# A transformer stage with query norms, layer-norm scaling and one wide pow on Pool

**Profiler page.** One profiled execution on the slowest core, in us unless ns is written; L12 is line 12 of the kernel. 1 busy time (PEld: TensorE's weight loads), 2 busy tenths in 40 slices (PEclk: granted clock), 3 DMA queues, 4 the chain that ended last, 5 costly groups with the idle time before them and its releaser, 6 DMA issues.

```text
span 790.4 us, 13629 instructions
## 1 busy us (share of the span) xinstructions
PE 660.2 (84%) x4296; PEld 478.1 (60%) x4297; DVE 462.6 (59%) x1012; ACT 397.7 (50%) x1067; POOL 383.7 (49%) x394
## 2 busy tenths in 40 slices
PE   6510399999599999998488899999999999999975
PEld 4410277787366666665255667766767766766664
DVE  3871033333133333321568888888888888888843
ACT  1100122323234444443266777788877777777771
POOL 1777100000252222100557777768777878877833
PEclk9655599999899999998789999999999999999987
DMA  7941423431110000000000000000000000000000
GB/s 261 430 185 47 133 74 101 113 85 62 40 32 15 13 13 14 7 0 2 0 1 1 1 1 2 2 2 1 1 2 2 1 4 8 5 9 8 5 7 18
DMA packets 21949, 33.71 MB, mean 43 GB/s; under 512 B 2949, under 2 KB 16821, under 8 KB 21249
## 3 DMA queue, kind: packets, MB, share of 16 engines
q1 hardware_dynamic: 14464, 26.37, 9.7%
q0 software_dynamic: 2048, 3.96, 1.7%
q10 hardware_dynamic: 5376, 2.62, 1.1%
HBM read 24.79 MB, written 8.39 MB: 42 GB/s over the span
## 4 chain that ended last, share of the span: by engine, by line
PE 21%; DVE 18%; issue 8%; ACT 4%; POOL 2%; DVEq 0%; POOLq 0%; ACTq 0%
PE bank L1061 5%; DVE t L1188 5%; DVE ss L1177 4%; PE bank L993 3%; PE bank L1078 3%; PE bank L974 3%; PE bank L966 3%; PE bank L1071 3%; DVE pa L1164 2%; DVE xh L1171 2%; DVE qkT L1154 2%; DVE t L1186 2%; ACT sq L1089 2%; ACT pa L1133 1%; POOL kn L1258 1%
## 5 line engine op out<-in xcount | busy, mean ns | idle before, releaser
L1133 ACT ACTIVATE pa<-bank,nb,rn 128x128 f32<-128x128 f32 x256 | 113.3, 461 | 26.5 <-DVE nb L1199 26.5
L737 POOL DMA_INDIRECT gy<-ybuf,gidx x32 | 32.4, 1011 | 138.9 <-SPq L722 128.4
L1252 POOL TENSOR_TENSOR rn<-ss,nhalf 128x8 f32<-128x8 f32 x32 | 52.8, 1649 | 66.0 <-DVE ss L1179 64.5
L573 PE MATMUL bank<-xsT,w 128*128 128x384 f32 (+1 forms) x256 | 79.5, 448 | 1.9 <-DMA w<-in_w 1.9
L661 DVE TENSOR_TENSOR h<-sg,bank 128x384 f32<-128x384 f32 (+1 forms) x64 | 31.2, 488 | 76.8 <-ACT sg L618 76.8
L618 ACT ACTIVATE sg<-bank 128x384 f32<-128x384 f32 (+1 forms) x64 | 28.0, 438 | 84.2 <-PE bank L573 82.5
L1061 PE MATMUL bank<-xhT,w 128*128 128x128 f32 x384 | 51.7, 285 | 19.6 <-DVE t L1188 15.3
L993 PE MATMUL bank<-wqkv,cT 128*128 128x512 f32 x128 | 65.1, 634 | 2.9 <-PEq L722 2.9
L804 ACT ACTIVATE ge<-bank 128x512 f32<-128x512 f32 x48 | 28.7, 597 | 75.7 <-PE bank L848 75.7
L772 DVE SCALAR_TENSOR_TENSOR hseq<-ge,selw,bank 128x512 f32<-128x512 f32 x32 | 23.9, 747 | 68.0 <-ACT ge L804 68.0
L1061 PEld LDWEIGHTS bank<-xhT,w 128*128 128x128 f32 x384 | 46.3, 195 | 26.4 <-issue 24.9
(11 more groups left out here) (157 smaller groups left out, 1591.2 us busy)
## 6 DMA issues: line engine op xcount, KB each, us to landing
w<-in_w SPq DMA_DIRECT2D x8, 512.0 KB, 3.6
xbuf<-zero SPq DMA_DIRECT2D x4, 640.0 KB, 10.4
xs<-xbuf SPq DMA_DIRECT2D x8, 320.0 KB, 4.1
wg<-in_wg SPq DMA_DIRECT2D x1, 2304.0 KB
wu<-in_wu SPq DMA_DIRECT2D x1, 2304.0 KB
wd<-in_wd SPq DMA_DIRECT2D x1, 2304.0 KB
w<-in_w SPq DMA_DIRECT2D x8, 256.0 KB, 3.4
wqkv<-in_wqkv SPq DMA_DIRECT2D x1, 1536.0 KB
```

The costliest lines, as they stand in the source:

```text
L573: ins = nc.tensor.matmul(bank[:, 2 * (u % 2) + j, 0:HALF[k]], w12[:, p, j * FF + f * 128:j * FF + (f + 1) * 128], xsT[:, p, starts[k]:star ...
L1133: ins = nc.scalar.activation(pa[:, par, b, :], bank[:, SB[par], b * S:(b + 1) * S], ACT.Exp, bias=nb[:, k % 2, h:h + 1], scale=rn[:, k % 2 ...
L1252: nc.gpsimd.tensor_tensor(rn[:, k % 2, 8:16], ss[:, k % 2, 8:16], g["nhalf"][:].to_broadcast([128, 8]), ALU.pow).then_inc(rnk_sb, 1)
```

**Old kernel.**

| what | value |
|---|---|
| time, median of 3 runs | 789.62 us (789.25 to 791.88) |
| profiled execution | 792.18 us, span 790.4 us |
| from 600 to 700 us of the span: busy PE, DVE, ACT, POOL | 92.23, 88.17, 76.91, 78.20 us |
| granted TensorE clock in that stretch | 1.00 of full speed |
| TensorE idle ahead of the first feed-forward matmuls (L1061) | 19.6 us, 15.3 of it until the rotation's products (DVE t, L1188) |

**Computes.**

```python
h = shift_token(x)
q, k, v = split(h @ wqkv)               # 8 heads of 64
q = l2norm(q) * qs;  k = l2norm(k) * ksc
q, k = rotary_xpos(q, k)
o = local_attention(q, k, v)            # scores * 8, window mask, softmax
x = x + o @ wo
h = shift_token(x)
h = (h - mean) / sqrt(var + 1e-5) * lg + lb
a, g = split(h @ w1 + b1)               # 341 + 341 hidden
x = x + (a * gelu(g, approximate=False)) @ w2 + b2
```

**Change tried.** Pool now takes the maximum with 1e-24 and one pow over all 16 norms of a tile, adds the rotation's two products over queries and keys in one instruction of 1024 columns, and multiplies all of it by the norms in another. The exponential has no scale any more, and its bias is the negated maximum as VectorE's reduction writes it, waited for by each half of the heads. Pool also takes the epsilon addition and the scaling of the layer norm from VectorE. The bias of the second feed-forward matmul is a row of its weights, fed by a hidden unit that is always one (gelu(8) x 0.125), so the row load and Pool's addition of it go. The residual buffer has 8 slots instead of 2.

```diff
-                    pe.wait_ge(add_sb, 2 * k + 2)
+                    pe.wait_ge(qk_sb, k + 1)
...
                     turn(TA, lambda b: qk[:, k % 2, b * 128:(b + 1) * 128], 4, qT_ps)
-                    pe.wait_ge(kn_sb, k + 1)
...
# ScalarE
-                    act.wait_ge(nb_sb, k + 1)
...
+                        act.wait_ge(nb_sb, 2 * k + 1 + par)
...
-                                                       bias=nb[:, k % 2, h:h + 1], scale=rn[:, k % 2, h:h + 1],
-                                                       accum_out=ls[:, k % 2, h:h + 1])
+                                                       bias=nb[:, k % 2, h:h + 1], accum_out=ls[:, k % 2, h:h + 1])
# VectorE
-                k, there = tile_of(n, 4)
-                if there:
-                    dve.wait_ge(rstd_sb, k + 1)
-                    wait(dve, xhT_ps, k)
-                    nc.vector.tensor_scalar(halves(xh[:]), c1[:, k % 2, 0:2, :], mv[:, 0:1], rstd[:], ALU.subtract,
-                                            ALU.mult).then_inc(xh_sb, 1)
...
-                    nc.vector.tensor_scalar_max(ss[:, k % 2, :], ss[:, k % 2, :], 1e-24).then_inc(ss_sb, 1)
...
-                        nc.vector.reduce_max(mx[:].rearrange("p (b w) -> p w b", w=2)[:, par],
-                                             bank[:, SB[par], :].rearrange("p (b s) -> p b s", b=4), X).then_inc(mx_sb, 1)
-                    dve.wait_ge(mx_sb, 2 * k + 2)
-                    dve.wait_ge(rnq_sb, k + 1)
-                    wait(dve, p_sb, 2 * k - 2)
-                    nc.vector.scalar_tensor_tensor(out=nb[:, k % 2, :], in0=mx[:], scalar=-1.0, in1=rn[:, k % 2, 0:8],
-                                                   op0=ALU.mult, op1=ALU.mult).then_inc(nb_sb, 1)
+                        nc.vector.tensor_reduce(nb[:, k % 2, :].rearrange("p (b w) -> p w b", w=2)[:, par],
+                                                bank[:, SB[par], :].rearrange("p (b s) -> p b s", b=4), X, ALU.max,
+                                                negate=True).then_inc(nb_sb, 1)
...
-                    nc.vector.tensor_scalar_add(ve[:], mv[:, 1:2], 1e-5).then_inc(ve_sb, 1)
# Pool
+                    pool.wait_ge(ss_sb, k + 1)
+                    wait(pool, qk_sb, k - 1)
+                    nc.gpsimd.tensor_scalar_max(ssm[:], ss[:, k % 2, :], 1e-24).then_inc(ssm_sb, 1)
+                    pool.wait_ge(ssm_sb, k + 1)
+                    nc.gpsimd.tensor_tensor(rn[:, k % 2, :], ssm[:], g["nhalf"][:].to_broadcast([128, 16]),
+                                            ALU.pow).then_inc(rn_sb, 1)
+
+                    pool.wait_ge(t_sb, 3 * k + 3)
+                    wait(pool, qk_sb, k)
+                    nc.gpsimd.tensor_tensor(raw[:], t1[:], t2[:], ALU.add).then_inc(add_sb, 1)
+                    pool.wait_ge(rn_sb, k + 1)
+                    pool.wait_ge(add_sb, k + 1)
+                    wait(pool, kT_ps, k - 1)
+                    nc.gpsimd.tensor_tensor(heads(qk[:, k % 2, :]), heads(raw[:]),
+                                            rn[:, k % 2, :].unsqueeze(2).to_broadcast([128, 2 * HEADS, DH]),
+                                            ALU.mult).then_inc(qk_sb, 1)
                 k, there = tile_of(n, 3)
                 if there:
-                    pool.wait_ge(c1_sb, k + 1)
-                    wait(pool, c2_sb, k - 7)
-                    nc.gpsimd.tensor_tensor(halves(c1b[:, k % 8, :]), c1[:, k % 2, 0:3:2, :],
-                                            halves(g["b2"][:, k // B, :]), ALU.add).then_inc(c1b_sb, 1)
...
-                    nc.gpsimd.tensor_tensor(rn[:, k % 2, 8:16], ss[:, k % 2, 8:16], g["nhalf"][:].to_broadcast([128, 8]),
-                                            ALU.pow).then_inc(rnk_sb, 1)
...
-                    nc.gpsimd.tensor_tensor(kn[:], t1[:, INNER:], t2[:, INNER:], ALU.add).then_inc(add_sb, 1)
-                    nc.gpsimd.tensor_tensor(qk[:, k % 2, 0:INNER], t1[:, 0:INNER], t2[:, 0:INNER], ALU.add).then_inc(add_sb, 1)
...
-                    nc.gpsimd.tensor_tensor(heads(qk[:, k % 2, INNER:]), heads(kn[:]),
-                                            rn[:, k % 2, 8:16].unsqueeze(2).to_broadcast([128, HEADS, DH]),
-                                            ALU.mult).then_inc(kn_sb, 1)
...
-                    nc.gpsimd.tensor_tensor(rn[:, k % 2, 0:8], ss[:, k % 2, 0:8], g["nhalf"][:].to_broadcast([128, 8]),
-                                            ALU.pow).then_inc(rnq_sb, 1)
...
+                    pool.wait_ge(mv_sb, k + 1)
+                    nc.gpsimd.tensor_scalar_add(ve[:], mv[:, 1:2], 1e-5).then_inc(ve_sb, 1)
                     pool.wait_ge(ve_sb, k + 1)
...
+                    pool.wait_ge(rstd_sb, k + 1)
+                    pool.wait_ge(h_sb, k + 1)
+                    wait(pool, xhT_ps, k)
+                    nc.gpsimd.tensor_scalar(halves(xh[:]), c1[:, k % 8, 0:2, :], mv[:, 0:1], rstd[:], ALU.subtract,
+                                            ALU.mult).then_inc(xh_sb, 1)
# host layout
-    w2 = np.concatenate([f["L1_ffn_w2"], pad], 1)
+    w2 = np.concatenate([f["L1_ffn_w2"], f["L1_ffn_b2"][:, None], pad[:, 1:]], 1)
+    unit = np.tile(np.array([0.125, 8.0], np.float32)[None, :, None], (DEPTH, 1, 1))
```

More of the change, by code:

```diff
@@ L30 @@
 HID = int(D * 4 * 2 / 3)
-HCH = [(0, 128), (128, 128), (256, HID - 256)]
+HCH = [(0, 128), (128, 128), (256, HID + 1 - 256)]
 DEPTH = 2
@@ L98, in build @@
         g["w2"] = sb("w2", [128, DEPTH, 3 * D])
-        g["b2"] = sb("b2", [128, DEPTH, D])
         g["lngb"] = sb("lngb", [128, DEPTH, 2])
@@ L128 @@
         ("w2", "w2"), ("lngb", "lngb"), ("b1", "b1"), ("shift", "shift")]
-LATE_ROWS = [("b2", DEPTH * D)]
-N_LATE = 16 * (len(LATE) + len(LATE_ROWS))
+N_LATE = 16 * len(LATE)
 def route(nc, a, g, bank, xbuf, stack, sb, sem):
@@ L228, in _ @@
                     sp.dma_start(g[sbuf][:], a[dram]).then_inc(g["late"], 16)
-                for name, n in LATE_ROWS:
-                    sp.dma_start(g[name][:].rearrange("p l d -> p (l d)"),
-                                 a[name][0, :].partition_broadcast(128)).then_inc(g["late"], 16)
             @block.tensor
@@ L898, in transformer @@
     t2 = sb("t2", [128, 2 * INNER], ctx=own)
-    kn = sb("kn", [128, INNER], ctx=own)
+    raw = sb("raw", [128, 2 * INNER], ctx=own)
     qk = sb("qk", [128, 2, 2 * INNER], ctx=own)
@@ L902, in transformer @@
     v = sb("v", [128, 2, INNER], ctx=own)
-    mx = sb("mx", [128, HEADS], ctx=own)
     nb = sb("nb", [128, 2, HEADS], ctx=own)
@@ L909, in transformer @@
     oT = sb("oT", [128, INNER], ctx=own)
-    c1 = sb("c1", [128, 2, 3, DH], ctx=own)
-    c1b = sb("c1b", [128, 8, D], ctx=own)
+    c1 = sb("c1", [128, 8, 3, DH], ctx=own)
+    c1x = sb("c1x", [128, 4, D], ctx=own)
     stats = sb("stats2", [128, 6], ctx=own)
@@ L914, in transformer @@
     ve = sb("ve", [128, 1], ctx=own)
+    ssm = sb("ssm", [128, 16], ctx=own)
     rstd = sb("rstd2", [128, 1], ctx=own)
@@ L922, in transformer @@
     qk_ps, v_ps, v_sb, sq_sb = (sem("d_" + n, own) for n in ("qk_ps", "v_ps", "v_sb", "sq_sb"))
-    ss0_sb, ss_sb, rnk_sb, rnq_sb = (sem("d_" + n, own) for n in ("ss0_sb", "ss_sb", "rnk_sb", "rnq_sb"))
-    t_sb, add_sb, kn_sb = (sem("d_" + n, own) for n in ("t_sb", "add_sb", "kn_sb"))
+    ss_sb, ssm_sb, rn_sb = (sem("d_" + n, own) for n in ("ss_sb", "ssm_sb", "rn_sb"))
+    t_sb, add_sb, qk_sb = (sem("d_" + n, own) for n in ("t_sb", "add_sb", "qk_sb"))
     qT_ps, kT_ps, qT_sb, kT_sb = (sem("d_" + n, own) for n in ("qT_ps", "kT_ps", "qT_sb", "kT_sb"))
-    s_ps, mx_sb, nb_sb, p_sb = (sem("d_" + n, own) for n in ("s_ps", "mx_sb", "nb_sb", "p_sb"))
+    s_ps, nb_sb, p_sb = (sem("d_" + n, own) for n in ("s_ps", "nb_sb", "p_sb"))
     rl_sb, pn_sb = (sem("d_" + n, own) for n in ("rl_sb", "pn_sb"))
     pT_ps, pT_sb, o_ps, oT_sb = (sem("d_" + n, own) for n in ("pT_ps", "pT_sb", "o_ps", "oT_sb"))
-    wo_ps, c1_sb, c1b_sb, h_ps, h_sb = (sem("d_" + n, own) for n in ("wo_ps", "c1_sb", "c1b_sb", "h_ps", "h_sb"))
+    wo_ps, c1_sb, h_ps, h_sb = (sem("d_" + n, own) for n in ("wo_ps", "c1_sb", "h_ps", "h_sb"))
     st_sb, mv_sb, ve_sb, rstd_sb, xh_sb = (sem("d_" + n, own) for n in ("st_sb", "mv_sb", "ve_sb", "rstd_sb", "xh_sb"))
@@ L1029, in _ @@
                     edge(pe, n, h_sb, k)
-                    nc.tensor.matmul(bank[:, VB, 0:DH], g["shift"][:], c1[:, k % 2, 2, :], start=True,
+                    nc.tensor.matmul(bank[:, VB, 0:DH], g["shift"][:], c1[:, k % 8, 2, :], start=True,
                                      stop=True).then_inc(h_ps, 1)
@@ L1087, in _ @@
                     act.wait_ge(qk_ps, k + 1)
-                    wait(act, ss0_sb, k)
+                    wait(act, ss_sb, k)
                     nc.scalar.activation(sq[:], bank[:, Q:K + 1, :].rearrange("p a d -> p (a d)"),
@@ L1110, in _ @@
                     wait(act, xh_sb, k - 1)
-                    nc.scalar.copy(c1[:, k % 2, 1, :], bank[:, VB, 0:DH]).then_inc(h_sb, 1)
```

(85 more changed lines are left out.)

**Outcome.** Run time went up by 6.6%.

The changed kernel takes 842.02 us, the median of 4 runs (840.42 to 843.63), against 789.43 us for the kernel before in the same rounds: a ratio of 1.066, with a 95% interval of 1.063 to 1.069. The profiled execution has a span of 840.0 us, 49.6 us more than before. The medians lie 52.6 us apart, because the profiled execution of the kernel before (792.18 us) was 2.75 us slower than its median.

A forecast was written before the change was run, and what follows sets the result against it. The loop across engines through Pool's scaling was taken to bound the transformer stage: 12.97 us a step, 1.38 us over the step before, 43 us over 31 steps. Forecast: 832 us, between 812 and 850.

The forecast's parts named there:

- the loop through Pool: Transformer stage: queries' and keys' transposition, next tile's Q and K matmuls, Pool's scaling, next transposition; claimed to bind at 12.97 us.
- The length of the loop: One query and key transposition to the next: 5.07 + 0.2 + 2.9 + 2.4 + 2.0 + 0.4 = 12.97 us.
- Its terms: Pool's part of the loop: pow of 16 columns about 2.9 us, addition of 1024 columns 2.4, product 2.0.
- Two small terms: Also on the loop: Pool's maximum, estimated at 0.2 us, and handovers, 0.4 us.
- the pow would outlast the rotation: On Pool, the pow of 16 columns, about 2.9 us, ends after the rotation and so delays the addition.
- The step it was compared with: Transformer step before the change, from one query and key transposition to the next: 632.13 - 620.54 = 11.59 us.
- the forecast growth of 1.38 us a step: Loop of 12.97 us against the step before: 1.38 us more, 43 us over the 31 steps between 32 tiles.
- the relief of VectorE is hidden: Operations taken from VectorE (norm scaling, small ones) shorten only work that the longer loop hides.
- what the layer norm does on Pool: Layer norm operations moved from VectorE to Pool: the loop's sum has no term for them.
- The way to a faster kernel that the prediction named: Fixed cost dominates Pool's wide operations, the loop stops binding, TensorE's 15.3 us rotation wait goes: 774 us; chance of faster 0.05.
- Pool's four: Pool's maximum, pow, addition and product on the loop; fitting into about 6.1 us, they would stop it binding.

**Why the prediction was right in its cause and short in its size.**

The main cause of the slowdown is that the queries' norm now lies on the loop that paces the transformer stage. A tile's queries and keys can be transposed only when Pool has scaled them, and the next tile's projection stands behind that transposition in TensorE's order. With the queries' norm alone put back (8-column pows, separate 512-column additions, only the keys multiplied, the scale in the exponential again) and all else of the change kept, the kernel took 782.2 us. With the whole change it took 842.0 us, and the kernel before took 790.1 us in the same rounds as the 782.2. So that part costs 59.9 us, and the rest of the change together gains about 8.

Point by point:

- That the loop through Pool would bind was right: TensorE's transpositions of queries and keys waited 59.5 us for Pool in the changed kernel, against 12.4 us before and 12.6 us with the queries' norm put back, where no steady step shows such a wait.
- The length of the loop, from one transposition of queries and keys to the next, was forecast as 12.97 us and measured 12.90 us where nothing else interfered. Its terms were forecast as 2.9 us for the pow, 2.4 for the addition and 2.0 for the product, and measured 2.93, 2.35 and 1.90 us. Two small terms were forecast without a row to size them, 0.2 us for the maximum and 0.4 for handovers; they measured 0.26 and 0.33 us. That the pow would outlast the rotation was right too: with a pow of 8 columns, the keys' norms used for the queries as well, the kernel took 812.8 us, so the second 8 columns are worth 29.2 us.
- The step it was compared with was mis-sized. The prediction read the step before from a single one, 11.59 us; every second step before took about 12.1 us, and the mean over the 31 steps was 367.51 / 31 = 11.86 us. So the forecast growth of 1.38 us a step, 43 us over 31 steps, measured 12.90 - 11.86 = 1.04 us, 32 us. Of the difference of about 10.5 us, 8.4 come from the step before and the rest from the length of the loop.
- Two terms were missing, and more than made up for it. The first is a collision. Pool's feed-forward product ran beside VectorE's softmax products, which took 1.24 and 1.28 us instead of 0.69, and put 0.76 us on the loop in 7 steps and 0.22 us in 5: 6.4 us. With that product cut to 16 columns the kernel took 835.7 us, 6.4 us less. The second is TensorE's clock. Five of the first six steps, entered after waits for Pool of 2.0 to 8.4 us, ran in part at the lower clock, with the projection on the loop at 2.7 to 3.6 us instead of 1.88. They took 14.6 to 15.5 us, 10.1 us over 12.9 in all, of which 4.2 lie in the first two steps, whose clock was lowered before the change too.
- So the forecast of 832 us came near 842.0 us partly by luck, with errors of opposite signs: about 10.5 us too much in one term, 16.5 us missing in two others.
- That the relief of VectorE is hidden was right: TensorE's wait ahead of the first feed-forward matmuls fell from 19.6 to 6.0 us in the changed kernel, and the time did not follow.
- But the prediction put what the layer norm does on Pool at nothing, and it was not free. With the layer norm alone put back on VectorE the kernel took 835.4 us, 6.6 us less. Part of that is the collision above, since Pool then finished the feed-forward product sooner in the earlier steps; part lies behind the last transposition. Where the loop is short again, the rest of the change together is worth about 8 us (782.2 us, 1.0% below the kernel before); how much of it is VectorE's relief no run separates.
- The way to a faster kernel that the prediction named, wide operations whose cost is largely fixed, so that Pool's four fit into about 6.1 us, did not occur. They took 7.44 us: from 512 to 1024 columns the addition grew by 1.08 us, 85% of its 1.27 us, and from 8 to 16 columns the pow by 1.28 us.

**What to carry to other kernels.**

Before work is merged into fewer, wider instructions, see which consumer waits for the first part of it: here the queries needed no norm before their transposition, and joining them to the keys made the earlier half wait for the whole. In a software pipeline with a fixed order per engine, follow the loop from one instruction to the same instruction a step later across all engines; an engine that is busy half of the span can be the one that closes it. And take the step it replaces as a mean over many steps, not from one.

**What the runs showed of the hardware that was not expected.**

The collision of Pool and VectorE looks like turns. In the changed kernel the view of the tile hh, over 600 to 640 us, gives the two feed-forward products (duration ns min/median/max, first and last start):

```profile
L1264 POOL TENSOR_TENSOR hh<-ag,gl x2: 993/1222/1450, 620.1 to 621.0; 128x384 f32<-128x384 f32 x2
```

They started at 620.06 and about 621.0, and the two end together at 622.46, so the first took 0.99 us and ended at 621.05. VectorE's first softmax product, issued at 620.36, ended at 621.60, 0.55 us after that; Pool's second ended 0.86 us after 621.60; VectorE's second, issued at 621.72, ended at 623.00, 0.54 us after 622.46. Each looks as if it waited for the other's end and then ran. The Trainium skill, "SBUF — State Buffer", section "Who interferes with whom", says that a VectorE instruction with two SBUF inputs contends with a GpSimd instruction that reads SBUF, since its second input comes through the shared read interface, and that the order of issue decides which of the two blocks. The trace agrees: the products with two SBUF inputs went from 0.69 us to 1.24 and 1.28 us.

TensorE's clock was the other surprise. In the changed kernel's first six steps, with waits for Pool of 8.4 down to 2.0 us, the granted clock averaged 0.72 to 0.88 in every step but the fifth, which ran at 1.00; from 500 to 700 us, with waits of 1.2 to 1.3 us, it was 1.00. In the kernel before it was 1.00 from the third step on, where the waits for Pool were 1.0 us and less. That the waits set the clock is inferred from these rows. The Trainium skill, "TensorE: Matmul & The Clock Gate", section "What's actually happening", describes two clock states that depend on how busy the engine has been; the change from 1.88 to 3.24 us for the same four matmuls agrees with that.

A pow on Pool is dear by the column: 0.55 us at one column, 1.65 us at 8 and 2.93 us at 16. Its last 8 columns cost 1.28 us, more than the 1.08 us of 512 further columns of an addition.
